# Expert gate and up products in three fp32r parts, with the last query chunk last and q/k in halves

## The diff under test

The weights are read into one fp32 buffer per pair; ScalarE writes their rounded fp32r part and VectorE the rest, and the same is done with the turned rows. Each gate or up product becomes three fp32r products. Result copies move from VectorE to ScalarE, and `turn` moves ahead of the second expert's gate and up. Layer norm, projection and HBM exchange of the first q/k go in two halves, fewer row items come ahead of the first head, and the padding rows of q/k are written early. The second sequence's attention takes the fourth 256-query chunk of three of the four head groups last (three more visits; two of them load q and k again), so that projection, layer norm, routing and scatter of the first six of its eight tiles lie among the last heads.

```diff
 def pair(L, it, j):                                    # TensorE
-    pe.wait_ge(w_in[j], it * 32 + (32 * NPAIR // 2 * L + 32))
-    pe.wait_ge(xeT_sb, it * 2 + (NPAIR * L + j + 1))
-    for a in range(2):
-        gate_up(L, it, j, a)
+    pe.wait_ge(w_lo, it * 4 + (2 * NPAIR * L + 2 * j + 2))
+    pe.wait_ge(x_lo, it * 2 + (NPAIR * L + j + 1))
+    gate_up(L, it, j, 0)
+    if not (isinstance(it, int) and j):
+        turn(L, it + j, 1 - j)
+    gate_up(L, it, j, 1)
...
-        mm(PS[:, 2 + c, 0:CAP], wgt[j][:, a, c * P:(c + 1) * P], rhs, start=True, stop=True)
-        mm(PS[:, 4 + c, 0:CAP], wut[j][:, a, c * P:(c + 1) * P], rhs, start=True, stop=True)\
-            .then_inc(gu_ready, 1)
+        for u in range(2):
+            high, low = [w[j][:, u, a, c * P:(c + 1) * P] for w in (whi, wlo)]
+            o = PS[:, 2 + 2 * u + c, 0:CAP]
+            mm(o, high, xeT[j][:, cols], start=True, stop=False)
+            mm(o, high, xlow[j][:, cols], start=False, stop=False)
+            ins = mm(o, low, xeT[j][:, cols], start=False, stop=True)
+        ins.then_inc(gu_ready, 1)
...
+def weights_high(L, it, j, u):                         # ScalarE
+    act.wait_ge(w_in[j], it * 32 + (32 * NPAIR // 2 * L + 32))
+    nc.scalar.activation(whi[j][:, u], wgu[j][:, u], ACT.Copy).then_inc(w_hi, 1)
...
+        for a in range(2):                             # ScalarE, was on VectorE
+            act.wait_ge(y_ps, it * 4 + (2 * NPAIR * L + 2 * j + a + 3))
...
+def weights_low(L, it, j, u):                          # VectorE
+    dve.wait_ge(w_hi, it * 4 + (2 * NPAIR * L + 2 * j + u + 1))
+    tt(wlo[j][:, u], wgu[j][:, u], whi[j][:, u].bitcast(F32), ALU.subtract).then_inc(w_lo, 1)
+def x_low(L, it, j):
+    dve.wait_ge(xeT_sb, it * 2 + (NPAIR * L + j + 1))
+    tt(xlow[j], flat(0, 2)[:, 0:PAIR], xeT[j].bitcast(F32), ALU.subtract).then_inc(x_lo, 1)
...
+VISITS = [(0, g, tuple(range(NCH))) for g in range(NG)] + [(1, g, tuple(range(NCH - 1))) for g in range(NG - 1)] +\
+    [(1, NG - 1, tuple(range(NCH)))] + [(1, g, (NCH - 1,)) for g in range(NG - 2, -1, -1)]
...
-            ln(5, 1)                                   # TensorE, behind the last head
-            for f in (4, 5):
-                scores(f, 5)
-            for f in (4, 5):
-                counts(f)
-            pe.wait_ge(slot_ready, 6)
-            shared(1)
+            last_part()
             experts(1)
...
+def last_part():                                       # TensorE
+    two = LAST_ROWS[0:2]
...
+    gate_up_rows(1, 0)
...
+    for k in two:
+        out_late(k)
+    gate_up_rows(1, 1)
+    for k in LAST_ROWS[2:4]:
+        row_item(k)
+    down_rows(1, 0)
+    row_item(LAST_ROWS[4])
...
```

More of the change, by code:

```diff
@@ L70 @@
 C_TOK, C_EID, C_K, C_N = 560, 576, 581, 585
[L73 to L118, removed]
-def rows_at(step):
-    return [k for k, s in enumerate(ROW_STEP) if s == step]
[L125 to L132, removed]
-LAST = [(0, 1), (1, 3), (3, 6), (6, 8)]
-LAST_PE = 6
-ROUTES = [(0, 0, HT // 2), (0, HT // 2, HT), (1, 0, HT), (0, 0, HT), (1, 0, HT // 2), (1, HT // 2, HT)]
+ROUTES = [(0, 0, HT // 2), (0, HT // 2, HT), (1, 0, HT), (0, 0, HT), (1, 0, HT - 2), (1, HT - 2, HT)]
 L1 = 3
@@ new lines @@
+HALF = min(n for n, s in enumerate(STEPS) if VISITS[s[0]][0] == 1)
+UNIT_FIRST = [min(n for n, s in enumerate(STEPS) if s[:2] == unit) for unit in UNITS]
+UNIT_STEP = [max(n for n, s in enumerate(STEPS) if s[:2] == unit) for unit in UNITS]
+UNIT_OF = [UNITS.index(s[:2]) for s in STEPS]
+DIAG = [n for n, (v, c, j, p) in enumerate(STEPS) if j >= 2 * c]
+U_LAST = len(UNITS) - 1
+LOADED = [v for v in range(len(VISITS)) if v < 2 or VISITS[v][:2] != VISITS[v - 2][:2]]
+LAG = 3
+V_LN1, V_X, V_J, V_ROUTE, V_C = 1, 2, 3, NG, NG + 1
@@ new lines, with steps_of @@
+COMB_STEPS = (20, 24, 28, 32)
+V_LAST = len(VISITS) - 1
+TAIL = len(STEPS) + 1000
+O_STEPS = [FIRST[V_LAST - 2] + 2 * i for i in range(HT - 2)]
+S_STAT, S_ROWS, S_TURN, S_SCORE = FIRST[V_LAST - 1] - 2, FIRST[V_LAST - 1], FIRST[V_LAST - 1] + 1, FIRST[V_LAST] - 1
+S_GROUP, S_EXP, S_HOT, S_GATE, S_COUNT = [FIRST[V_LAST] + k for k in (1, 3, 4, 4, 6)]
+SCAT_STEPS = list(range(FIRST[V_C] + 10, FIRST[V_C] + 10 + K * HT))
+SCAT_LAST = list(range(S_COUNT + 3, len(STEPS) + 5))
+def steps_of(b):
+    return range(HALF) if b == 0 else range(HALF, len(STEPS))
@@ new lines, in step_width, with row_items @@
+def step_width(n):
+    v, c, j, p = STEPS[n]
+    return P if j == 2 * c + 1 else TC
+def row_items(v):
+    items = []
+    for U, (vu, c) in enumerate(UNITS):
+        if vu == v:
+            pieces = [("R", i, k, min(TC, (i + 1) * P - k * TC), hp, (i, k, hp) == (2 * c + 1, c, 1))
+                      for i in (2 * c, 2 * c + 1) for k in range(c + 1) for hp in range(2)]
+            if U > 2 and UNITS[U - 1][0] == v:
+                pieces.insert(3, ("T", U - 1))
+            items += pieces
+            if U < 2 or c == VISITS[v][2][-1]:
+                items.append(("T", U))
+    if v == 0:
+        items = [("J", 0, q, h) for h in range(2) for q in range(2)] + items
+    if v == V_X:
+        items[8:8] = [("X", 0), ("X", 1)]
+    for at, h in ((30, 0), (6, 1)):
+        if v == V_X + h:
+            items[at:at] = [("J", 1, q, h) for q in range(2)]
+    if v == V_C:
+        items.insert(2, ("C", L1))
+    return items
@@ new lines, with row_steps @@
+EXTRA = [(O_STEPS[i], ("O", i)) for i in range(HT - 2)] + [(S_TURN, ("Y", 0, 3)), (S_TURN + 1, ("Y", 3, 6)), (S_SCORE, ("S", 4)),
+         (S_COUNT, ("C", 4)), (TAIL, ("O", 6)), (TAIL, ("O", 7)), (TAIL, ("Y", 6, 8)), (TAIL, ("S", 5)), (TAIL, ("C", 5))]
+PLAIN = [(v, item) for v in range(len(VISITS)) for item in row_items(v)]
+N_EARLY = PLAIN.index((0, ("T", 1))) + 1
+def row_steps():
+    steps, end = [-1] * N_EARLY, 0
+    for v, visit in enumerate(VISITS):
+        mine = [k for k, (vk, item) in enumerate(PLAIN) if vk == v and k >= N_EARLY]
+        last = max(UNIT_FIRST[U] for U, (vu, c) in enumerate(UNITS) if vu == v) - 2
+        begin = 0 if v == 0 else max(end, FIRST[v - 1] + 4)
+        steps += [begin + i * (last - begin) // len(mine) for i in range(len(mine))]
+        end = last
+    for U, unit in enumerate(UNITS):
+        assert U < 2 or steps[PLAIN.index((unit[0], ("T", U)))] < UNIT_FIRST[U]
+    assert steps == sorted(steps)
+    return steps
@@ L151, in pv_bank, with units_at, loads @@
+def units_at(step, delay, b):
+    return [U for U, s in enumerate(UNIT_STEP) if s + delay == step and VISITS[UNITS[U][0]][0] == b]
+LAST = [(0, 1), (1, 3), (3, 6), (6, 8)]
+LAST_PE = 6
+def loads(v):
+    return sum(u <= v and u % 2 == v % 2 for u in LOADED)
 def pv_bank(U, a):
@@ L292, in program @@
         s_const = sem("s_const")
-        s_x = sem("s_x")
+        s_x = [sem(f"s_x{h}") for h in range(4)]
         s_cen = sem("s_cen")
@@ L382, in _ @@
             sp.dma_start(ebb[:], ebias.partition_broadcast(P)).then_inc(s_cen, 16)
+            for h in range(1, 4):
+                x_in_part(h)
             sp.wait_ge(s_zero, 2)
@@ L499, in spread_sums @@
                             .then_inc(rep_done[U % 2], 16)
[L501 to L510, removed]
+            for h in range(2):
+                for k in range(2 * h, 2 * h + 2):
+                    projected(k)
+                if h == 0:
+                    sp.wait_ge(qk_const, 16 * 6)
+                    sp.wait_ge(s_zero1, 2)
+                    sp.wait_ge(s_fill, 64)
+                    sp.wait_ge(s_filly, 32)
+                for j in range(2):
+                    sp.wait_ge(qk_out[j], 16 * 3 * (h + 1))
+                visit_in(0, slice(512 * h, 512 * h + 512), (qk_half, qk_in[0])[h])
+            visit_in(1, slice(0, T), qk_in[1])
+            for step in range(len(STEPS) + DRAIN):
+                for b in range(B):
+                    for U in units_at(step, RECIP + 2, b):
+                        if U < U_LAST:
+                            spread_sums(U)
                 for k in rows_at(step):
@@ L513, in _ @@
                         projected(k)
[L514 to L517, removed]
+                if step in FIRST[1:-1] and FIRST.index(step) + 1 in LOADED:
+                    v = FIRST.index(step) + 1
+                    if v == NG:
+                        for j in range(2):
+                            sp.wait_ge(qk_out[j], 16 * 6 * 2)
+                    sp.wait_ge(st_ready, step)
+                    visit_in(v, slice(0, T), qk_in[v % 2])
+            sp.wait_ge(pv_done, len(STEPS))
             expert_pairs(1)
@@ L598, in _ @@
             results(0)
+            for k in range(2):
+                zero_k(k, s_zero1)
             nc.gpsimd.memset(vs[:, :, :, 1, :], 1.0).then_inc(v_ones, 1)
[L600 to L606, removed]
+            for b in range(B):
+                heads(b)
+            for tk in range(len(SCAT_LAST), K * HT):
+                scatter_one(1, 1, tk // K, tk % K)
             results(1)
@@ L654, in experts @@
+            def last_part():
+                silu_rows(1, 0)
```

(201 more changed lines are left out.)

608 lines of the change are left out of this document (345 added, 263 removed).

## The computation

```python
x = x + 0.5 * ffn(layernorm(x)); x = x + attn(layernorm(x)); x = x + 0.5 * ffn(layernorm(x))
# ffn: 32 experts, 4 per token out of the 4 best of 8 groups, 320 slots per expert
buf = zeros((E + 1, capacity, d)).at[e_s, p_s].set(xf[tok])[:E]
h = silu(einsum('ecd,edh->ech', buf, wg)) * einsum('ecd,edh->ech', buf, wu)   # d = 128, h = 256
out_e = einsum('ech,ehd->ecd', h, wd)           # gathered back to the tokens, weighted, added
shared = silu(xf @ sg) * (xf @ su) @ sd         # added for all tokens
# attn: 16 heads, latent 64: att = softmax(causal(qc @ k.T / 8)); y = att @ v; y @ Wo + bo
```

## Baseline

| what | value |
| --- | --- |
| median of three runs | 1137.76 us |
| profiled execution: its own time / its span | 1139.64 us / 1137.8 us |
| busy share PE / PEld / DVE / ACT / POOL | 79 / 64 / 50 / 36 / 29% |
| granted TensorE clock, mean | 0.933 |
| ACT copy of the turned rows, 128x640 (L665) | 703 ns |
| ACT SiLU, 128x320 (L674) | 437 ns |
| DVE product for h, 128x320 (L989) | 488 ns |
| DVE copies of a pair's results (L996, L997, L999, L1000) | 424, 272, 294, 425 ns |
| POOL result scatter, five per pair (L592) | 971 ns |

### One profiled run, no edit

The page is one execution under the profiler, slowest core; times in us unless marked ns, Lnnn a source line. Parts: engine busy times, 40 slices in busy tenths (PEclk is TensorE's granted clock), DMA queues, the critical chain, the costliest instruction groups (busy, mean ns, idle before and its releaser), DMA issues.

```text
span 1137.8 us, 16411 instructions
## 1 busy us (share of the span) xinstructions
PE 902.3 (79%) x5169; PEld 733.4 (64%) x5169; DVE 566.0 (50%) x1624; ACT 405.4 (36%) x803; POOL 331.4 (29%) x327
## 2 busy tenths in 40 slices
PE   2306499999267999998999799999899762999993
PEld 1204277777125898997998488979788631777773
DVE  6532144444427867665662565746441441444444
ACT  2100022222131556564561554646476110222223
POOL 2645515555400010000010000141420064355551
PEclk9999799999678999999999899999999765999996
DMA  9400225454361001024101001111100102345535
GB/s 353 187 30 26 62 64 155 143 152 142 121 193 33 10 24 43 22 51 120 51 23 45 1 10 40 36 51 51 52 26 20 35 26 62 94 144 164 157 101 188
DMA packets 96243, 94.11 MB, mean 83 GB/s; under 512 B 15273, under 2 KB 83003, under 8 KB 95414
## 3 DMA queue, kind: packets, MB, share of 16 engines
q1 hardware_dynamic: 86966, 81.00, 23.6%
q0 software_dynamic: 9216, 12.33, 3.4%
HBM read 54.95 MB, written 37.03 MB: 81 GB/s over the span
## 4 chain that ended last, share of the span: by engine, by line
PE 64%; DVE 13%; another core or an unknown queue 10%; issue 4%; ACT 3%; DMA 3%; SPq 2%; POOL 1%; POOLq 0%; DVEq 0%; ACTq 0%
PE PS L1364 20%; PE PS L1258 7%; PE PS L1320 7%; PE PS L1345 6%; PE PS L1259 5%; PE PS L1395 3%; PE PS L1232 3%; PE PS L1271 3%; DVE mxp L1041 2%; DVE xs L1023 2%; ACT area_o L665 2%; PE PS L1323 1%; PE PS L1213 1%; PE PS L1348 1%
## 5 line engine op out<-in xcount | busy, mean ns | idle before, releaser
L1364 PE MATMUL PS<-pT,area_v 128*128 128x256 f32 (+1 forms) x1280 | 305.7, 362 | 0.1
L1041 DVE TENSOR_REDUCE mxp<-PS 128x2 f32<-128x512 f32 (+1 forms) x320 | 198.0, 631 | 150.4 <-PE PS L1320 73.7
L741 ACT ACTIVATE pT<-PS 128x512 f32<-128x512 f32 (+1 forms) x320 | 176.1, 553 | 188.5 <-PE PS L1348 105.4
L1364 PEld LDWEIGHTS PS<-pT,area_v 128*128 128x128 f32 x1280 | 214.2, 194 | 14.4 <-ACT area_o L703 0.3
L592 POOL DMA_INDIRECT ybuf<-area_o,yidx x160 | 155.4, 971 | 171.8 <-DVE area_o L1000 74.0
L578 POOL TENSOR_TENSOR area_o<-area_o,rden 128x512 f32<-128x512 f32 x32 | 40.8, 1274 | 504.9 <-DMA rden<-den 500.1
L1320 PE MATMUL PS<-Kz,Qx 128*128 128x256 f32 (+1 forms) x640 | 169.5, 355 | 20.4 <-DVE mxp L1041 13.7
L551 POOL DMA_INDIRECT xbuf<-xn,sidx x128 | 124.5, 973 | 108.0 <-issue 62.4
L1345 PE MATMUL PS<-Qx,Kz 128*128 128x256 f32 (+1 forms) x640 | 143.1, 305 | 7.2 <-ACT pT L741 5.8
L1320 PEld LDWEIGHTS PS<-Kz,Qx 128*128 128x128 f32 x640 | 113.7, 196 | 43.8 <-DVE mxp L1041 24.1
L1258 PE MATMUL PS<-area_o,area_v 128*128 128x320 f32 x256 | 96.0, 457 | 19.5 <-ACT area_o L665 14.9
(11 more groups left out here) (161 smaller groups left out, 933.1 us busy)
## 6 DMA issues: line engine op xcount, KB each, us to landing
area_v<-xbuf SPq DMA_DIRECT2D x32, 340.0 KB, 3.3
area_v<-in_L_ffn_wg_dram SPq DMA_DIRECT2D x32, 256.0 KB
area_v<-in_L_ffn_wu_dram SPq DMA_DIRECT2D x32, 256.0 KB
area_v<-in_L_ffn_wd_dram SPq DMA_DIRECT2D x64, 128.0 KB
rden<-den SPq DMA_DIRECT2D x256, 32.0 KB, 1.9
yg<-ybuf SPq DMA_DIRECT2D x24, 256.0 KB, 4.0
qkbuf<-stage SPq DMA_DIRECT2D x24, 256.0 KB, 3.1
xbuf<-Kz SPq DMA_DIRECT2D x4, 1360.0 KB, 11.1
```

What stands on the lines that cost most here:

```text
L741: nc.scalar.activation(pT[:, N % 4, 0:w], PS[:, 2 + N % 2, 0:w], ACT.Exp).then_inc(exp_done, 1)
L1041: nc.vector.tensor_reduce(mxp[:, i, c, 2 * hp:2 * hp + 2], PS[:, k % 2, 0:2 * w].rearrange("p (h w) -> p h w", h=2), AX.X, ALU.max).then_i ...
L1364: ins = mm(PS[:, pv_bank(U, a), (p + 1) * TC - w:(p + 1) * TC], value_and_ones(j, h), pT[:, N % 4, a * w:(a + 1) * w], start=(first and p ...
```

## On the chip

The edit cost 1.7% of the run time.

| what | before | after |
| --- | --- | --- |
| median time, 8 runs each | 1137.47 us (1134.12 to 1139.91) | 1156.09 us (1153.54 to 1160.74) |
| profiled execution: own time / span | 1139.64 / 1137.8 us | 1158.83 / 1157.0 us |
| granted TensorE clock, mean | 0.933 | 0.924 |
| one pair of experts, first and second expert stage | 8.66 and 8.69 us | 10.15 and 10.05 us |

The kernel became slower: 1.0168 times the time before, 95% interval 1.0148 to 1.0188. A pair's time here is the stretch from the first turn to the last down product, divided by 16.

A forecast was written before the change was run, and what follows sets the result against it. The prediction took TensorE to bound the expert stages and summed 1138 - 40 (expert pairs) - 33 (behind the last head, net of the heads) - 14 (middle) - 3 (start) = 1048 us, range 1010 to 1092 us.

The forecast's parts named there:

- 40 to be gained: Both expert stages: 1.25 us off each pair, 40 us for 32 pairs.
- The expert stages are bound by TensorE: Expert stages: TensorE sets the time, busy 129.60 of 144 us in the second, 9.0 us a pair.
- 0.7 us a pair from fp32r products: Expert gate and up: three fp32r products replace one fp32 product of 0.54 us, about 0.7 us a pair less.
- The changed order should remove about as much waiting: Expert pairs: turning earlier and result copies off DVE save about as much again as the 0.7 us a pair.
- ScalarE and VectorE stay below TensorE: Expert pairs: ACT gains roughly 2.5 us on some 2.5, DVE about 0.7 on 4, both below PE's 7 us.
- The stretch behind the last head, the heads, the middle and the start: Outside the expert stages: 33 us less behind the last head net of the heads, middle about 14, start perhaps 3.
- the 12 us given back in the heads: Attention heads, already filled by PE: work moved there from behind the last head lengthens them by 12 us.
- the 45 us moved: Between last head and second expert stage: some 45 us of the 90 us leave, as six of eight tiles move.
- The rival named, about 1157 us: Expert pairs: late rests add 2 us each, 64 us in all; tail and middle save only 45; slower: chance 0.05.

## Review

### Why the prediction was wrong

The forecast was 1048 us, faster than before; measured were 1156.1 us, 1.7% slower than before, outside the range of 1010 to 1092.

**The main cause.** In both kernels a pair of experts is a loop through GpSimd's train of five indirect result scatters, 6.07 us long. While a train runs, TensorE's completion signals can come late, the last of them about 1 us after its last scatter. Before, the signals held were those of down and of the turn; a few short copies stood behind them, and the next train began about 2.6 us after the last. After, they are those of the second expert's gate and up products (the SiLU that wait for them start a median of 2.4 and 2.8 us behind the records in the 32 pairs), with SiLU, product, part of down and the result copies still to come: the gap is 4.0 us in the median, and a pair takes 10.1 us where it took 8.7. With the scatters left out the changed kernel took 1051.8 us and the kernel before 1095.6 us; so they cost 104.3 and 41.9 us, 88.3 and 18.2 of it in the 32 pairs. That is 70.1 us more in the pairs, against the 24.4 us that the new pairs gain without scatters: some 46 us lost. With the result rows written by an ordinary DMA from SyncE to consecutive rows, without their placement by index, the changed kernel took 1052.0 us. Of the 108 us between forecast and measurement, 86 lie in the expert stages (40 to be gained, 46 lost).

**"The expert stages are bound by TensorE": the step that failed.** It was read from TensorE's busy time, 129.60 of 144 us. The remaining 14 us were passed over, and so were GpSimd's 75.68 busy us, which in trains of five with 2.6 us between them fill the stage from the first results on. Without the scatters the kernel before runs a pair in 8.0 to 8.2 us, 0.5 to 0.6 us faster: TensorE was close to the limit, but the loop was the limit. The Trainium skill, "Trainium Kernel Development and Optimization", section Performance Expectations, calls matmul busy time a bad metric for the distance to roofline, because matmuls are pipelined; this case agrees: in the first expert stage of the kernel before, the same 700 matmul records were busy for 123.42 of 132.20 us, and for 120.03 of 122.20 us once the scatters were gone.

**0.7 us a pair from fp32r products: right.** Three of them take 0.44 us where one fp32 product took 0.54. Without scatters the pair went from 8.0 to 7.2 us in the first stage and from 8.2 to 7.4 in the second, all changes to the pair together. Over 32 pairs that is 24.4 us, and none of it arrived.

**"The changed order should remove about as much waiting" (some 0.55 us a pair): wrong in sign.** It moved the waits to where more work follows them. TensorE's waits for the product that feeds down were not on the list before and take 19.0 us in 100 us now. Moving the turn alone back gave 1154.3 us, so it is not the turn's place; nor do the copies lengthen the chain on ScalarE: in 30 of 32 pairs they start within 0.1 us of the recorded end of their down product. Putting all of the old pairs back, with the rest of the change kept, gave 1116.6 us: the new pairs cost 39.5 us where 40 were to be gained.

**ScalarE and VectorE stay below TensorE: right**, 70.96 and 75.40 us busy of 162.50, and with the scatters gone TensorE was busy 108.92 of 109.20 us beside them.

**The stretch behind the last head, the heads, the middle and the start: right in sign, mis-sized.** They were to give 33 + 14 + 3 = 50 us and give 20.9 with the old pairs kept. Behind the last head 94.8 us became 55.2 (39.6 saved, 45 forecast); the middle saved 19.7 us with the attention of the first sequence counted in (14 forecast), the start 4.9 (3). The term that failed is the 12 us given back in the heads: the attention of the second sequence grew by 34.8 us, of which TensorE's own busy time is 22.7 (237.7 to 260.4 us). Of the 45 us moved, all but 12 had been expected to hide in heads that TensorE already fills.

**The rival named, about 1157 us, met the time but not the mechanism.** It had the rests of rows and weights late. The waits of TensorE's products for those rests sum to 1.7 us in the whole second expert stage; and the 26.2 us wait of ScalarE behind the last head didn't return.

**What stays open:** why a scatter by index from GpSimd delays TensorE's signals, and what sets the moment at which the delay begins, 3 to 5.6 us after a train's start. No run kept the trains of five and removed only the delay, so its part, apart from the train's own 6.07 us, is read from the traces and not measured by itself. The share of the lower clock was not measured by itself either; the stage with the lower clock had the shorter pairs.

### What to carry to other kernels

An engine with half its time free can still be the limit, if its work comes in trains and something behind each train waits for the end of it: lay the trains end to end, add the gap that a dependent chain leaves between them, and compare that with the stage before costing the busiest engine. Where signals of an engine come in late behind GpSimd's scatters, what counts is how much work stands between the late signal and the next scatter; writing contiguous rows with an ordinary DMA took the whole loss away here, but that kernel left the placement by index undone, so it shows what there is to gain and not yet how. Leaving the suspected engine's work out of the kernel before, in one run, tells which loop sets the time, and is best done before a faster matmul is written.

### What the runs showed of the hardware

TensorE's completion signals trail the ends in the records while GpSimd issues indirect scatters of 128 rows (0.97 us each, one per 1.275 us): those of the second expert's gate and up in the kernel after by a median of 2.4 us for the first of the two and at most 3.9 us, measured up to the start of SiLU. In the runs without these scatters, and with the ordinary DMA in their place, SiLU starts 0.04 us behind every record. Held signals can be let go together; in the pair shown above the last scatter's own completion signals follow directly. From the trace's semaphore records of the kernel after, for the pair shown above (us):

```
turn L1486, record ends 1022.01     signal 1023.43
gate/up L1514, record ends 1022.89  signal 1025.57
gate/up L1514, record ends 1023.77  signal 1025.64
last scatter L662, 16 signals       1025.65 to 1025.79
```

A longer burst of scatters shows a longer delay. In the kernel before, the profile's one wait of 26.2 us on ScalarE behind the last head ends with the signal of a gate and up matmul of the shared expert: its record ends at 935.72, its signal comes at 959.01, after the last of 32 row scatters ended at 954.6. A down matmul recorded at 932.06 to 934.0 signals at 958.25. No run took these row scatters out. The Trainium skill, "Perfetto Trace Analysis", section Per-instruction lifecycle, says that the end reported for a TensorE instruction is computed from its size and that the way of its signal isn't in the profile. The trace agrees: a record that ends at 1022.89 with its signal at 1025.57 looks like a matmul long done, and "remote" is all that the waits show.
